# Query features from high and low parts of q, formed a chunk ahead on GpSimd

## The edit

From chunk 3 on, the query features are made by two matmuls per row group instead of one, with `form` in fp32r against a high and a low part of q, added up in the same bank. GpSimd makes the two parts of q (and k, with the same instructions) for chunk k + 2 while chunk k is attended to, after `output_deviation` and before `deviation` of that chunk; they have one buffer each, so it waits for the scores of the chunk before. Chunks 0 to 2 keep the fp32 matmul. `scores` and `query_rest` are as before. The projections of q and k move up by one chunk, so that a second unit goes into chunk 0, into another bank, and its copy on ScalarE stands between the two copies of v.

```diff
--- before.py
+++ after.py
@@ -125,6 +125,8 @@
         mix_all = sb("mix_all", [P, NCH, NR, NE])
 
         qk = [sb(f"qk{b}", [P, 6, GRP]) for b in range(2)]
+        part_hi, part_lo = (sb(f"qk_{n}", [P, 6, P], F32R) for n in ("hi", "lo"))
+        form_r = sb("form_r", [P, P], F32R)
         x_hi, x_lo = sb("x_hi", [D, P], F32R), sb("x_lo", [D, P], F32R)
         qf = [sb(f"qf{b}", [P, NH, P]) for b in range(2)]
         qx = sb("qx", [P, NG, P])
@@ -182,7 +184,9 @@
         ovar_ready, ors_ready, o_ready, out_saved = (sem(n) for n in ("ovar_ready", "ors_ready", "o_ready", "out_saved"))
         pool_step, table_ready = sem("pool_step"), sem("table_ready")
         steady_ready = sem("steady_ready")
+        form_ready, parts_ready = sem("form_ready"), sem("qk_parts_ready")
         N_INIT_G = 5
+        IN_PARTS = 3
         LAG = 1
         FIRST_BANKS = [(C, FB, B)] * (NCH - 2) + [(C, DB, B), (bank[0], bank[1], EB)]
         SECOND_BANKS = [(DB, EB, C)] * (NCH - 2) + [(C, DB, B), (bank[0], DB, B)]
@@ -202,7 +206,7 @@
 
         def unit_chunk(U):
 
-            return max(0, U - 5)
+            return max(0, U - 6)
 
         with nc.Block() as block_:
             @block_.sync
@@ -262,6 +266,10 @@
 
                     if n % CPG == 0 or n == 1:
                         wait_qk(n)
+                    if n >= IN_PARTS:
+                        if n == IN_PARTS:
+                            pe.wait_ge(form_ready, 1)
+                        pe.wait_ge(parts_ready, 2 * (n - IN_PARTS + 1))
                     if n == 0:
                         pe.wait_ge(in_cst, 16)
                     if n >= 2:
@@ -276,10 +284,15 @@
                     if n >= 2:
                         pe.wait_ge(dl_ready, n - 1)
                     b, cols = (n // CPG) % 2, slice((n % CPG) * P, (n % CPG + 1) * P)
-                    for g in range(4):
-                        rows = slice(32 * g, 32 * g + 32)
-                        mm = nc.tensor.matmul(abcd[:, g, :], form[rows, 0:P], qk[b][rows, 0:4, cols],
-                                              start=True, stop=True, skip_group_check=True)
+                    for i, part in enumerate((part_hi, part_lo) if n >= IN_PARTS else (None,)):
+                        for g in range(4):
+                            rows = slice(32 * g, 32 * g + 32)
+                            if n >= IN_PARTS:
+                                mm = nc.tensor.matmul(abcd[:, g, :], form_r[rows, :], part[rows, 0:4, :],
+                                                      start=(i == 0), stop=(i == 1), skip_group_check=True)
+                            else:
+                                mm = nc.tensor.matmul(abcd[:, g, :], form[rows, 0:P], qk[b][rows, 0:4, cols],
+                                                      start=True, stop=True, skip_group_check=True)
                     mm.then_inc(qf_done, 1)
 
                 def query_rest(n):
@@ -330,6 +343,8 @@
                 def attend(k, d):
 
                     if d == 0:
+                        if k == 1:
+                            pe.wait_ge(qk_ready, 8)
                         if k:
                             pe.wait_ge(x1_ready, k)
                             pe.wait_ge(st_ready, 2 * k)
@@ -508,10 +523,10 @@
                     for U in range(4, 4 * NGRP):
                         if unit_chunk(U) == k and U != 4:
                             pe.wait_ge(at_ready, 2 * n + 1)
-                            project_unit(U, B)
+                            project_unit(U, FB if U == 6 else B)
                     grow_delta(k)
                     values(n, 0)
-                    pe.wait_ge(qk_ready, min(k + 7, 4 * NGRP + 1))
+                    pe.wait_ge(qk_ready, min(k + 8, 4 * NGRP + 1) if k else 7)
                     values(n, 1)
                     if k:
                         bias2(c)
@@ -762,9 +777,11 @@
                     if n < LAST:
                         take_keys(n)
                     for U in range(4, 4 * NGRP):
-                        if unit_chunk(U) == k and U != 4:
+                        if unit_chunk(U) == k and U not in (4, 6):
                             take_unit(U, B)
                     take_values(n, 0)
+                    if k == 0:
+                        take_unit(6, FB)
                     take_values(n, 1)
                     take_turned_x1(k)
                     if k:
@@ -1104,6 +1121,21 @@
                     pool.wait_ge(x_parts_ready, 2 * n + 1)
                     nc.gpsimd.tensor_tensor(x_lo[:], xT_all[:, cols], x_hi[:], ALU.subtract).then_inc(x_parts_ready, 1)
 
+                def query_key_parts(n):
+
+                    b, cols = (n // CPG) % 2, slice((n % CPG) * P, (n % CPG + 1) * P)
+                    if n == IN_PARTS:
+                        pool.wait_ge(in_cst, 16)
+                        nc.gpsimd.tensor_copy(form_r[:], form[:, 0:P]).then_inc(form_ready, 1)
+                        pool.wait_ge(qk_ready_v, 3)
+                    if n == IN_PARTS or n % CPG == 0:
+                        pool.wait_ge(qk_ready, 5 + 4 * (n // CPG))
+                    if n > IN_PARTS:
+                        pool.wait_ge(s_done, n)
+                    nc.gpsimd.tensor_copy(part_hi[:], qk[b][:, :, cols]).then_inc(parts_ready, 1)
+                    pool.wait_ge(parts_ready, 2 * (n - IN_PARTS) + 1)
+                    nc.gpsimd.tensor_tensor(part_lo[:], qk[b][:, :, cols], part_hi[:], ALU.subtract).then_inc(parts_ready, 1)
+
                 def key_products(n):
 
                     pool.wait_ge(k2_ready, n + 1)
@@ -1201,6 +1233,8 @@
                         routing_mix(c)
                     if c >= 1:
                         output_deviation(c - 1)
+                    if IN_PARTS <= k + 2 <= LAST:
+                        query_key_parts(k + 2)
                     deviation(k)
                     if k + 1 < LAST:
                         key_products(k + 1)
```

## What the kernel has to compute

```python
def taylor_exp(x):                       # f(x) = [1, x / d^{1/4}, vec(x x^T) / (sqrt(2) * sqrt(d))]
    ...
q = (hidden_states @ Wq)...              # 16 heads of 16 features; k likewise, v 16 heads of 64
qf = taylor_exp(q)
kf = taylor_exp(k)
A = jnp.tril(jnp.einsum('bhnf,bhmf->bhnm', qf, kf))
y = jnp.einsum('bhnm,bhme->bhne', A, v)
z = 1.0 / (jnp.einsum('bhlf,bhlf->bhl', qf, jnp.cumsum(kf, axis=2)) + EPS)
x = _layernorm(x + (y * z)... @ Wo)
...
h = jax.nn.gelu(_mixture(xf, C1, W1), approximate=False)   # C1, C2, C3: top 3 of 12 experts, softmax
y = _mixture(h, C2, W2) + C3 @ b2
x = _layernorm(x + y)
```

## Where the time went without the edit

| what | value |
| --- | --- |
| median of 3 runs | 387.45 us (387.32 to 387.60) |
| the profiled execution's own time | 387.23 us |
| its span | 385.3 us |
| TensorE matmuls busy | 364.3 us, 95% |
| VectorE busy | 266.6 us, 69% |
| ScalarE busy | 264.8 us, 69% |
| GpSimd busy | 141.9 us, 37% |
| chain that ended last | 74% TensorE, 13% ScalarE, 6% GpSimd, 3% VectorE |
| of it, query features (L281) | 4% |
| ScalarE idle before the query squares (L621) | 27.5 us, all of it put down to L281 |
| mean granted clock of TensorE | 0.994 |

### One profiled run, no edit

The page is one execution under the profiler, slowest core; times in us unless marked ns, Lnnn a source line. Parts: engine busy times, 40 slices in busy tenths (PEclk is TensorE's granted clock), DMA queues, the critical chain, the costliest instruction groups (busy, mean ns, idle before and its releaser), DMA issues.

```text
span 385.3 us, 13318 instructions
## 1 busy us (share of the span) xinstructions
PE 364.3 (95%) x5549; PEld 279.1 (72%) x5549; DVE 266.6 (69%) x664; ACT 264.8 (69%) x533; POOL 141.9 (37%) x245
## 2 busy tenths in 40 slices
PE   7898999999999999999999999999999999999882
PEld 3566778777777877777787777777777877878651
DVE  2536577777768676786767677777767868775884
ACT  3685767768767775776777677767767866776452
POOL 2299243161613316162241615225161522511122
PEclk9999999999999999999999999999999999999997
DMA  7800000000000000000000000000000000000000
GB/s 248 277 37 2 5 0 4 9 2 3 9 2 9 2 10 2 3 9 2 10 3 9 3 3 7 4 9 4 3 9 2 9 3 9 2 11 0 2 2 21
DMA packets 5411, 7.29 MB, mean 19 GB/s; under 512 B 668, under 2 KB 4200, under 8 KB 5352
## 3 DMA queue, kind: packets, MB, share of 16 engines
q1 hardware_dynamic: 5208, 6.35, 5.3%
q10 hardware_dynamic: 144, 0.09, 0.1%
HBM read 5.39 MB, written 1.05 MB: 17 GB/s over the span
## 4 chain that ended last, share of the span: by engine, by line
PE 74%; ACT 13%; POOL 6%; DVE 3%; issue 3%; POOLq 0%; DVEq 0%; ACTq 0%
PE ef L352 7%; PE s L378 7%; PE ef L417 7%; PE ef L355 6%; PE abcd L309 5%; PE abcd L311 4%; PE abcd L310 4%; ACT L672 4%; PE abcd L303 4%; PE abcd L281 4%; ACT prod L683 4%; PE ef L364 3%; PE ef L309 2%; PE abcd L240 2%; PE abcd L394 2%
## 5 line engine op out<-in xcount | busy, mean ns | idle before, releaser
L1119 POOL TENSOR_TENSOR kf<-k 128x1088 f32<-128x1088 f32 x30 | 66.7, 2245 | 10.4 <-ACT k L725 10.4
L355 PE MATMUL ef<-v,at 128*64 128x66 f32 x1024 | 60.3, 222 | 0.2 <-issue 0.2
L352 PE MATMUL ef<-st,qf 128*64 128x66 f32 x960 | 58.4, 223 | 1.5
L355 PEld LDWEIGHTS ef<-v,at 128*64 128x64 f32 x1024 | 53.8, 137 | 1.3 <-issue 1.3
L352 PEld LDWEIGHTS ef<-st,qf 128*64 128x64 f32 x960 | 51.9, 138 | 2.9 <-issue 2.8
L621 ACT ACTIVATE qf<-abcd,cst 128x1024 f32<-128x1024 f32 x32 | 33.9, 1110 | 27.5 <-PE abcd L281 27.5
L854 DVE SCALAR_TENSOR_TENSOR at<-abcd,cst 128x1024 f32<-128x1024 f32 x32 | 38.7, 1224 | 11.4 <-ACT abcd L634 11.4
L672 ACT ACT_TABLE_LOAD x32 | 41.1, 1283 | 1.7 <-PEq L1246 1.2
L1124 POOL TENSOR_TENSOR ve<-mv,cst 128x1 f32<-128x1 f32 x16 | 3.0, 190 | 104.8 <-DVE mv L892 104.8
L930 DVE TENSOR_TENSOR prod<-ef,mix_all 128x512 f32<-128x512 f32 x28 | 19.4, 693 | 31.4 <-PE ef L311 31.4
L378 PEld LDWEIGHTS s<-v,kf 128*64 128x64 f32 x840 | 28.1, 137 | 17.8 <-issue 16.0
(11 more groups left out here) (179 smaller groups left out, 827.9 us busy)
## 6 DMA issues: line engine op xcount, KB each, us to landing
out<-x_all SPq DMA_DIRECT2D x16, 64.0 KB, 1.5
xT_all<-xT SPq DMA_DIRECT2D x1, 960.0 KB, 8.4
w_raw<-w1T SPq DMA_DIRECT2D x1, 768.0 KB, 4.3
w_raw<-w2T SPq DMA_DIRECT2D x1, 768.0 KB, 9.8
w_raw<-wkv SPq DMA_DIRECT2D x1, 640.0 KB, 6.4
wo_sb<-wo SPq DMA_DIRECT2D x1, 512.0 KB, 9.3
wqk_sb<-wqk SPq DMA_DIRECT2D x1, 256.0 KB, 2.9
cst<-consts SPq DMA_DIRECT2D x1, 128.0 KB, 3.4
```

What stands on the lines that cost most here:

```text
L352: nc.tensor.matmul(ef[half, p, c:c + VW], qf[k % 2][:, h, half], st[:, h, :], start=first, stop=False, skip_group_check=True)
L355: mm = nc.tensor.matmul(ef[half, p, c:c + VW], at[:, h, half], v1[:, h, :], start=first and not k, stop=True, skip_group_check=True)
L1119: nc.gpsimd.tensor_tensor(out4, here, ahead, ALU.mult).then_inc(kp_ready, 1)
```

## Timing with the edit

New time over old: 0.9953, so close to no change.

| what | before | after |
| --- | --- | --- |
| median of 4 runs | 387.52 us (387.32 to 387.77) | 385.81 us (385.06 to 385.91) |
| ratio of the times | | 0.9953, 95% interval 0.9938 to 0.9968 |
| span of the profiled execution | 385.3 us | 384.0 us |
| TensorE matmuls busy | 364.3 us | 362.6 us |
| GpSimd busy | 141.9 us | 176.8 us |

The last row is the distance of GpSimd's variance step (`deviation`) of chunk 10 from that of chunk 4, divided by six: (258.36 - 121.58) / 6 before and (258.15 - 122.16) / 6 after. It is 0.13 us shorter, and 13 x 0.13 = 1.7 us, the whole measured gain.

The account below looks back on a forecast made before the run. The prediction took TensorE, busy for 95% of the span, to bound the kernel. It summed 387.45 - 5.7 (13 chunks x 0.44) + 0.5 to about 382.3 us, range 380.8 to 385.6.

Parts of the forecast that it names:

- The two passes hold TensorE for 0.63 us instead of 1.07: Query features on TensorE: two passes of 0.24 us plus 0.15 us of staggered starts, 0.44 us saved per chunk.
- the strongest way to a slower kernel: Query features on TensorE: row groups do not overlap, 1.92 us instead of 1.07, about 398.5 us; chance of slower 0.10.
- Nearly all of it reaches the end, since what follows on TensorE and ScalarE had waited for TensorE: After the query features: TensorE's next work and ScalarE's squares start sooner, so nearly all of 5.7 us is gained.
- GpSimd's two operations fit into its idle time: GpSimd between scores' end and its next duty: subtraction and copy, together at most 3.8 us, fit into idle 4.9 us.
- 0.5 us for a less well packed start, with the unit moved into chunk 0: Projection unit moved into chunk 0: costs TensorE what it saves in chunk 10, plus 0.5 us allowed for the start.

## Review

### Why the prediction was wrong

The forecast was 382.3 us (380.8 to 385.6), 5.2 us faster than the 387.5 us of before; the kernel takes 385.81 us, 1.7 us faster. The direction was right, the size was not, and the time lies outside the range.

**The main cause.** After the query features TensorE does the state growth of three heads and then the second half of the attention, and that half may not start before VectorE has normalised the first half out of the same accumulator. In the kernel before, TensorE took 1.42 us from the start of the query features to the start of that second half, and the normalisation was done 0.17 us before TensorE came to it. The change makes the query features 0.41 us shorter; TensorE then comes before the normalisation has ended, and the same stretch, now with a wait in it, takes 1.30 us. Only 0.12 to 0.13 us a chunk is left, 13 x 0.13 = 1.7 us for the 13 chunks with the new form. The trace shows the idle time, 0.20 us before the attention's weight load in each of 13 chunks, put down to VectorE's normalisation; there was none before. Three kernels show that this wait is what holds the gain:

- With the low pass left out, TensorE had 0.23 us less to do in each chunk; its idle time at this place grew from 0.20 to 0.43 us, and the time was 385.62 us, no different from the change (ratios to the kernel before 0.9958 and 0.9953).
- With two more heads of the state growth moved in front of the attention's second half, so that the wait is filled with work that has to be done anyway, the changed kernel took 383.41 us, 2.4 us less. A mean chunk was then 0.38 us shorter than before, of the 0.41 us saved.
- The same two heads moved in the kernel before, where there was no wait, gave 387.30 us beside 387.56 for the kernel before in the same comparison, no difference clear of noise.

**Step by step.**

- *The two passes hold TensorE for 0.63 us instead of 1.07.* Right: 0.66 us, of which the second pass is 0.23 us, as the kernel without the low pass shows (0.43 us). The four row groups overlap in the part format as well: the kernel's fp32r matmuls of 512 columns on 128 rows follow one another after 0.24 us, eight such would take 1.92 us, and the eight here take 0.66, 2.9 times less. The Trainium skill, "TensorE: Matmul & The Clock Gate", in "Why this matters for your kernels", says that matmuls on 32 rows each, placed in different row groups, run at the same time, with 3.07 times measured for four tiles of 512 columns. By that page the strongest way to a slower kernel, row groups that run one after the other, was unlikely; the trace agrees with the page.
- *Nearly all of it reaches the end, since what follows on TensorE and ScalarE had waited for TensorE.* This step failed: 1.7 us of the 5.7 us forecast for the 13 chunks (13 x 0.41 = 5.3 us as measured) reached the end. It looked at the very next matmuls (the state growth, which did start sooner) and at ScalarE, but not at the next wait in TensorE's own order. The timeline of before held the number: the normalisation was over at 199.23 us and the attention's second half began at 199.40. That slack of 0.17 us, less some 0.06 us that lie between the two in the changed kernel, where TensorE does wait (199.39 to 199.45), is all that a saving at this place can use, about 0.11 us. By this estimate the forecast would have been 13 x 0.11 = 1.4 us less, 386.1 us; the 0.06 us could be read only afterwards, and the slack alone gives 13 x 0.17 = 2.2 us, 385.3 us.
- *GpSimd's two operations fit into its idle time.* Right: 2.66 us a chunk, over 2.10 us before its next duty. With the parts formed but the old fp32 matmul kept, the kernel took 387.15 us beside 387.56 for the kernel before.
- *0.5 us for a less well packed start, with the unit moved into chunk 0.* Too much: the kernel that forms the parts and keeps the old fp32 matmul has the moved unit too. Its chunk 4 came 0.57 us later than before, but the later chunk that had lost the unit gave that back, and the whole shows no cost that can be measured.

The Trainium skill, "Perfetto Trace Analysis", section "Optimization Strategy", says to find the gaps of the engine one optimises and the semaphore each waits for. Here the gap that mattered did not yet exist in the trace of before; it had to be found from waits that were met just in time.

### What to carry to other kernels

Before counting a saving on the busiest engine, follow its order to the next places where it waits for another engine, even those without idle time in the trace, and take the distance between the releaser's end and the waiter's start. Where the releaser's own chain starts before the saved work, as the normalisation's does here, the saving passes only up to the smallest such slack, and a further speed-up of that work gave nothing here (385.62 us beside 385.81). Moving independent work into the gap did: 2.4 us for two heads' worth of state growth. It has to go together with the change, since alone it gave nothing.

### What the runs showed that was not expected

- The share of an engine in the chain that ended last can mislead. In the changed kernel GpSimd rose from 6% to 21% of the chain, yet with the same GpSimd work and the old matmul it had 0% and the time was that of before. The chain goes back through one releaser at each step, though an instruction can wait for several. The timeline of the changed kernel has an example: ScalarE's products are put down to GpSimd's mix_all, which ended at 202.60, while a matmul that they also wait for ended at 203.07, and they start at 203.16.

```profile
202.35 0.25 POOL L1184 TENSOR_TENSOR mix_all<-ex,wr 128x36 f32<-128x36 f32 x1 [1.56 <-DVE wr L943]
...
202.68 0.39 PE L324 MATMUL abcd<-w_hi,x1T_lo 128*128 128x512 f32 x1
...
203.16 1.15 ACT L698 ACTIVATE prod<-abcd,mix_all 128x128 f32<-128x128 f32 x4 [0.58 <-POOL mix_all L1184]
```

- GpSimd's 34.5 us of added element-wise work left VectorE's mask of the scores as it was, although both engines worked at the same time: its first half runs from 209.18 to 210.41 us beside GpSimd's subtraction (209.00 to 210.82), and over all 32 of these operations (1024 elements, one operand from the accumulator `abcd`) the mean is 1225 ns with the added work and 1224 without, the longest 1227 and 1225.
